# Reordering the feed-forward stage, its loads and layer norm 1 of a cross-attention kernel on eight cores

## The chip, the cores and the metric

One Trainium2 chip; the kernel runs as one program on eight cores, two batches to a core, without communication between them. The metric is the device time of one execution in microseconds (us), that of the slowest core. TensorE does matmuls and transposes into PSUM, VectorE and ScalarE elementwise work, GpSimd a few small operations, and the queue of SyncE (SP) issues all loads, in the order in which the program writes them.

## What is computed

All data are float32. For each of 16 batches (S = 112 query rows, E = 512, 375 keys):

```
xn  = layernorm(x)
Q, Kn, Vn = xn Wq' + bq, xn Wk' + bk, xn Wv' + bv
K, V = ctx with its last 112 rows replaced by Kn, Vn
x   = x + softmax(Q K' / sqrt(512) + mask) V
z   = layernorm(x)
w   = (q - 7.5) * scale            # 4-bit weights, a scale per 64 inputs
h   = relu(z w_up + b_up + z A_up B_up)          # H = 2048, LoRA rank 16
out = x + h w_down + b_down + h A_down B_down
```

## The kernel before, in words

Every engine has its own instruction queue, written out by hand, with semaphores between them; an engine that waits holds up everything behind the wait in its own queue. Both batches of a core (T = 224 rows) go through together where they can.

**Split precision.** Most products are made of operands split in two fp32r parts, high and low: ScalarE writes the high part (a rounded copy), VectorE subtracts it from the original for the low part, and TensorE does three passes (high by high, low by high, high by low).

**Attention.** Layer norm 1 (`ln_sums`, `ln_spread`, GpSimd's `inv_root`, `ln_apply`) gives `x_norm`; `x_transpose` and `x_high`/`x_low` give `xT`. `project` does K, then Q, with the weights in four slices k of 128 inputs: for each slice it waits for `wk_hi`, then `x_lo`, then `wk_lo`. wk comes in two loads of 512 KB (`W_PARTS`), wq and wv in one of 1 MB each. `keep_clock` issues matmuls on zeros whose result is not used; `WARM` says how many at each of five places. Scores, softmax, V product and attention follow, batch 0 ahead of batch 1; `attended(b, half)` adds the residual and takes the sums of layer norm 2, `y_apply(b)` normalises, and `z_transpose(b)`/`z_copy(b, half)` give zT.

**Feed-forward.** There are 16 hidden tiles n of 128 units. The integer weights (`q_raw`, up and down parts together) come in eight pairs of tiles, 1 MB each (`load_q(i)` is tiles 2i and 2i+1); the pair of tiles 0 and 1 in two halves. On VectorE `dequantise_up(n)` makes the up part of `w_real` for one tile, `dequantise_down(i)` the down part for the two tiles of pair i. `weights_high(n)` on ScalarE writes `w_hi`, `weights_low(n)` on VectorE writes `w_lo`. For tiles under `WHOLE` = 7 only the down part is split, and the up product is one plain float32 pass (`up(n)`, or `up_half(n, b)` for one batch); from tile 7 both parts are split, so that `weights_high(n)` waits for `dequantise_up(n)`, `weights_low(n)` for `weights_high(n)`, and `up(n)` for `weights_low(n)`. `lora_up(n)` closes the sum of a tile; `hidden(n)` on ScalarE applies the relu twice (high part and raw), and `hid_low(n)` on VectorE subtracts.

TensorE's loop, for n = 0 to 13, is `lora_down_a(n)`, `down(n, 0)`, `down(n, 1)`, then `up(n+3)` and `lora_up(n+3)`. VectorE's loop has `hid_low(n)` first; for n of 5 and more there follow

```
weights_low(n + 3)
dequantise_down(n // 2 + 2)     # even n only
dequantise_up(n + 5)
```

so that a tile is dequantised two steps ahead of its `weights_low`. ScalarE's loop has `hidden(n)`, then `weights_high(n + 3)`. At the end `lora_down_b(b)` closes the output sums of batch b, VectorE adds the residual (one add of 112x512 for each batch), and SP stores each batch.

## Time and profile before

| | us |
|---|---|
| runs shown | 102.33 and 110.37, median 106.35 |
| profiled execution | 102.42 |
| its span on the slowest core (core 0) | 100.6 |
| spans of the eight cores | 97.4 to 100.6 |
| TensorE busy, slowest core | 91.1 (91% of the span) |
| VectorE busy | 73.7 (73%) |
| ScalarE busy | 46.8 (47%) |
| DMA moved | 18.32 MB |

The span is from the first to the last instruction of a core; the 1.82 us between 102.42 and 100.6 lie around it. Busy shares are means over stages with different limits, so they don't say what holds the end; the chain of waits does, which goes back from the last instruction and names at each step what released it.

### The profile page before, as it was taken

To read this page: it belongs to the slowest core of one execution; us is meant where nothing else is said; L and a number is where in the kernel's file an instruction comes from. 1 tells how busy PE (TensorE), PEld (TensorE's weight loads), DVE (VectorE), ACT (ScalarE), POOL (GpSimd) and SP (SyncE) were. 2 spreads that over 40 slices of the span, in tenths; PEclk is the share of its full clock that TensorE was granted. 3 is DMA by queue.
4 is the path that set the end of the run, shared out by engine and by line. 5 is a ranking of instruction groups with operands and counts; after the bars stand their busy time and mean duration, and the time that the engine had idled before them with its cause. 6 is when DMAs were issued, how large, how long until landed. Compare 5 with 4: busy or idle time off the path is not lost.

```text
span 100.6 us, 1452 instructions; the slowest of 8 cores (97.4 to 100.6 us)
## 1 busy us (share of the span) xinstructions
PE 91.1 (91%) x545; PEld 74.5 (74%) x546; DVE 73.7 (73%) x126; ACT 46.8 (47%) x93; POOL 4.0 (4%) x14
## 2 busy tenths in 40 slices
PE   5973699999999999799999999969999999999950
PEld 2331699998885667679998897858878998888720
DVE  0564748736983557788899999989989898993350
ACT  5012936809624014038965418477293934933200
POOL 3050000000000020300000000000000000000000
PEclk9999859999999999999999999999999999999999
DMA  2979999999999999999999996200000000000014
GB/s 50 182 208 363 329 322 292 265 288 228 226 211 235 312 296 339 335 332 302 287 309 318 347 331 247 117 15 7 0 0 0 0 0 0 7 0 0 0 47 135
DMA packets 6614, 18.32 MB, mean 182 GB/s; under 512 B 688, under 2 KB 2192, under 8 KB 6224
## 3 DMA queue, kind: packets, MB, share of 16 engines
q1 hardware_dynamic: 6608, 18.24, 59.7%
q8 instruction: 4, 0.07, 0.3%
q14 instruction: 2, 0.02, 0.0%
HBM read 17.78 MB, written 0.46 MB: 181 GB/s over the span
## 4 chain that ended last, share of the span: by engine, by line
PE 64%; DVE 17%; DMA 8%; ACT 4%; issue 2%; SPq 1%; DVEq 0%; ACTq 0%
PE ps L851 15%; PE ps L731 12%; PE ps L825 11%; DMA wk_raw<-in_w_qkv 8%; PE ps L759 6%; PE ps L780 5%; DVE w_real L574 5%; PE ps L745 4%; DVE w_real L564 4%; DVE w_lo L581 3%; PE ps L798 3%; PE ps L843 3%; ACT w_hi L387 2%; DVE hidT L587 2%; PE ps L834 1%
## 5 line engine op out<-in xcount | busy, mean ns | idle before, releaser
L851 PE MATMUL ps<-w_hi,hidT 128*112 128x512 f32 x64 | 22.6, 394 | 0.0
L387 ACT ACTIVATE w_hi<-w_real 128x1024 fp32r<-128x1024 f32 (+1 forms) x16 | 13.6, 869 | 15.4 <-DVE w_real L574 13.0
L581 DVE TENSOR_TENSOR w_lo<-w_real,w_hi 128x1024 fp32r<-128x1024 f32 (+1 forms) x16 | 15.8, 989 | 1.8 <-ACT w_hi L387 1.6
L851 PEld LDWEIGHTS ps<-w_hi,hidT 128*112 128x112 f32 x64 | 11.1, 174 | 2.8
L825 PE MATMUL ps<-z_split,w_hi 128*128 128x224 f32 x72 | 12.6, 275 | 0.0
L851 PE MATMUL ps<-w_lo,hidT 128*112 128x512 f32 x32 | 12.6, 392 | 0.0
L825 PEld LDWEIGHTS ps<-z_split,w_hi 128*128 128x128 f32 x72 | 11.3, 191 | 1.3 <-issue 0.5
L564 DVE SCALAR_TENSOR_TENSOR w_real<-q_raw,scale_up_sb 128x512 f32<-128x512 int32 x16 | 10.9, 684 | 0.0
L825 PE MATMUL ps<-z_split,w_lo 128*128 128x224 f32 x36 | 9.9, 274 | 0.0
L574 DVE SCALAR_TENSOR_TENSOR w_real<-q_raw,scale_down_sb 128x1024 f32<-128x1024 int32 x8 | 9.8, 1220 | 0.0
L396 ACT ACTIVATE hidT<-ps,cols_sb 128x224 fp32r<-128x224 f32 x16 | 7.0, 441 | 3.3 <-PE ps L834 3.2
L817 PE MATMUL ps<-zT,w_real 128*128 128x224 f32 x40 | 8.5, 354 | 0.0
L708 PE MATMUL ps<-zeros 128*128 128x512 bf16 x19 | 7.0, 507 | 1.2 <-POOL zeros L303 1.1
L731 PE MATMUL ps<-xT,wk_hi 128*128 128x224 f32 x32 | 5.7, 320 | 2.5 <-ACT wk_hi L334 2.5
L817 PEld LDWEIGHTS ps<-zT,w_real 128*128 128x128 f32 x40 | 7.4, 189 | 0.5 <-issue 0.2
L587 DVE TENSOR_TENSOR hidT<-hid_raw,hidT 128x224 fp32r<-128x224 f32 x16 | 6.2, 387 | 2.0 <-ACT hid_raw L397 2.0
L731 PEld LDWEIGHTS ps<-xT,wk_hi 128*128 128x128 f32 x32 | 5.3, 239 | 3.0 <-issue 3.0
L397 ACT ACTIVATE hid_raw<-ps,cols_sb 128x224 f32<-128x224 f32 x16 | 7.1, 446 | 0.0
L825 PEld LDWEIGHTS ps<-z_split,w_lo 128*128 128x128 f32 x36 | 6.9, 192 | 0.0
L843 PE MATMUL ps<-hidT,lora_a_down 128*32 128x224 f32 x32 | 5.8, 269 | 1.0 <-DVE hidT L587 1.0
L851 PEld LDWEIGHTS ps<-w_lo,hidT 128*112 128x112 f32 x32 | 5.6, 175 | 1.0
L780 PE MATMUL ps<-v,pT 128*112 128x256 f32 (+1 forms) x18 | 5.9, 460 | 0.0
(89 smaller groups left out, 139.8 us busy)
## 6 DMA issues: line engine op xcount, KB each, us to landing
q_raw<-in_q_up_down SPq DMA_DIRECT2D x7, 1024.0 KB, 21.8
k_raw<-in_ctx_k SPq DMA_DIRECT2D x2, 528.0 KB, 13.5
wk_raw<-in_w_qkv SPq DMA_DIRECT2D x2, 512.0 KB, 8.8
wq_raw<-in_w_qkv SPq DMA_DIRECT2D x1, 1024.0 KB, 11.5
wv_raw<-in_w_qkv SPq DMA_DIRECT2D x1, 1024.0 KB, 12.7
v<-in_ctx_v SPq DMA_DIRECT2D x2, 512.0 KB, 11.6
q_raw<-in_q_up_down SPq DMA_DIRECT2D x2, 512.0 KB, 17.1
lora_raw<-in_lora SPq DMA_DIRECT2D x1, 1024.0 KB, 20.1
```

Of the source, the lines that this page charges most:

```text
L387: act.activation(w_part(0, n, part), w_real(n)[:, part, :], ACT.Copy).then_inc(w_hi, 1)
L397: act.activation(hid_raw[:, slot, :], ps[:, HID[slot], 0:T], ACT.Relu, bias=bias).then_inc(hid_hi, 1)
L564: dve.scalar_tensor_tensor(w_real(n)[:, 0, :].rearrange("p (k h) -> p k h", k=KT), q_raw(n)[:, 0, :].rearrange("p (k h) -> p k h", k=KT), ...
L574: dve.scalar_tensor_tensor(real[:, :, 1, :], raw_tile[:, :, 1, :], -ZERO_POINT, scale_down_sb[:].unsqueeze(1).broadcast_to([P, 2, E]), ALU ...
L581: dve.tensor_tensor(w_part(1, n, part), w_real(n)[:, part, :], raw(w_part(0, n, part)), ALU.subtract).then_inc(w_lo, 1)
L587: dve.tensor_tensor(hidT[1][:, slot, :], hid_raw[:, slot, :], raw(hidT[0][:, slot, :]), ALU.subtract).then_inc(hid_lo, 1)
L731: mm = pe.matmul(ps[:, banks[f], 0:T], w[i][:, k, f * P:(f + 1) * P], xT[j][:, k, :], start=(k == 0 and (i, j) == PASSES[0]), stop=(k == K ...
L780: mm = pe.matmul(ps[0:S, AV[b][half], 0:E // (b + 1)], pT[:, b, t * S:(t + 1) * S], v[:, b, t, part], start=(i == 0), stop=(i == VT - 1))
L817: pe.matmul(ps[:, HID[n % HID_SLOTS], 0:T], w_real(n)[:, 0, k * P:(k + 1) * P], zT[:, k, :], start=(k == 0), stop=False)
L825: pe.matmul(ps[:, HID[n % HID_SLOTS], 0:T], w_part(a, n, 0)[:, k * P:(k + 1) * P], z_split[b][:, k, :], start=(k == 0 and (a, b) == PASSES ...
L843: mm = pe.matmul(ps[0:2 * R, LORA_V, 0:T], a_both, hidT[b][:, n % HID_SLOTS, :], start=(n == 0 and b == 0), stop=(n == HT - 1 and b == 1))
L851: mm = pe.matmul(ps[0:S, ACC[b], :], hidT[a][:, n % HID_SLOTS, rows_of(b)], w_part(c, n, 1), start=(n == 0 and (a, c) == PASSES[0]), stop= ...
```

## The change

- **Loads.** wk comes in four loads of 256 KB. The scales of the up weights come in four loads of four tiles (before: 2, 6 and 8 tiles), the up LoRA factor in four parts and the down one by itself. Pair 1 of the integer weights (tiles 2 and 3, 1 MB) is issued directly behind the up half of pair 0, ahead of `scale_down`, the down half of pair 0 and `lora_raw` part 0; the value bias row is issued ahead of the second batch's keys.
- **Layer norm 1** is applied, transposed and copied in halves of 256 columns. The high part of wk slice 0 is copied by VectorE, ahead of `x_low`; K's passes start with the high by high passes of slices 0 and 1. `WARM` is 11, 1, 1, 2, 2 (before 12, 2, 2, 2, 2), and the fourth place is taken by up tile 2.
- **Up tile 2** is done in batch halves like tiles 0 and 1: its batch 0 half ahead of `z_transpose(1)`, its batch 1 half ahead of all three `lora_up`.
- **VectorE's order.** `dequantise_up(1)` goes ahead of `attended(1, 1)` and `dequantise_up(2)` directly behind it, `weights_low(1)` ahead of `hid_low(0)`. From n = 5 on the loop dequantises tile n + 3 and then does `weights_low(n + 3)`, with `dequantise_down` behind it.
- **ScalarE's order.** `b_up_high(0)` goes ahead of `z_copy(1, ...)`; from n = 4 on `weights_high(n + 2)` follows `hidden(n)` (before: n + 3).
- **The end.** The last down tile of batch 1 goes in two column halves to PSUM banks of their own; the sum of its other tiles is added while TensorE works on. Each half is added and stored by itself, the last one from ScalarE's queue.

```diff
-WARM = (12, 2, 2, 2, 2)
+WARM = (11, 1, 1, 2, 2)
-W_PARTS = (((0, 2), (2, 4)), ((0, 4),), ((0, 4),))
-SCALE_PARTS = ((0, 2), (2, HT // 2), (HT // 2, HT))
+W_PARTS = (((0, 1), (1, 2), (2, 3), (3, 4)), ((0, 4),), ((0, 4),))
+SCALE_PARTS = ((0, 4), (4, HT // 2), (HT // 2, 3 * HT // 4), (3 * HT // 4, HT))
@@ SyncE
             load_first_q(0, s_q_up)
+            load_q(1)
             sp.dma_start(scale_down_sb[:], scale_down).then_inc(s_scale_down, 16)
             load_first_q(1, s_q_down)
-            sp.dma_start(lora_raw[:, 0:LORA_PART], lora[:, 0:LORA_PART]).then_inc(s_lora[0], 16)
+            load_lora(0)
+            load_q(2)
             load_scale_up(1)
-            load_q(1)
-            load_q(2)
-            sp.dma_start(lora_raw[:, LORA_PART:LORA_A_UP], lora[:, LORA_PART:LORA_A_UP]).then_inc(s_lora[1], 16)
+            load_lora(1)
             load_q(3)
...
@@ ScalarE
-            x_high(0)
-            x_high(1)
-            for k in range(KT):
+            for b in range(NB):
+                for half in range(2):
+                    x_high(b, half)
+            for k in range(1, KT):
                 w_high(k, 0, s_wk, wk_raw, wk, 1.0, wk_hi)
...
+            b_up_high(0)
             for half in range(2):
                 z_copy(1, half)
-            act.wait_ge(s_lora[0], 16)
-            b_up_high(0)
...
-                    weights_high(6)
-                elif n > 3 and n + 3 < HT:
-                    weights_high(n + 3)
+                elif n > 3 and n + 2 < HT:
+                    weights_high(n + 2)
...
             stack_high(vl_stack, LORA_V, vl_hi)
+            act.wait_ge(out_done, 3)
+            act.dma_start(out[1, :, E // 2:E], y[0:S, 1, E // 2:E]).then_inc(s_out, 16)
@@ VectorE
+            dve.wait_ge(s_wk[0], 16)
+            dve.tensor_copy(wk[0][:, 0, :], wk_raw[:, 0, :]).then_inc(wk0_hi, 1)
             for b in range(NB):
                 x_low(b)
...
             dequantise_up(0)
+            dequantise_up(1)
             attended(1, 1)
-            dequantise_up(1)
+            dequantise_up(2)
             y_apply(1)
...
-            dequantise_up(2)
             weights_low(0)
+            weights_low(1)
             for n in range(HT):
                 hid_low(n)
                 if n == 0:
-                    weights_low(1)
                     dequantise_up(3)
...
                     dequantise_up(7)
+                elif n == 4:
                     weights_low(6)
-                elif n == 4:
                     weights_low(7)
-                    dequantise_down(4)
-                    dequantise_up(8)
-                    dequantise_up(9)
-                else:
-                    if n + 3 < HT:
-                        weights_low(n + 3)
-                    if n + 4 < HT and n % 2 == 0:
+                    b_low(lora_b_up, LORA_B_UP, 2, LORA_PART, b_up_hi, 3, b_up_lo)
+                elif n + 3 < HT:
+                    dequantise_up(n + 3)
+                    if n == 5:
+                        dequantise_down(4)
+                    weights_low(n + 3)
+                    if n % 2 == 0 and n + 4 < HT:
                         dequantise_down(n // 2 + 2)
-                    if n + 5 < HT:
-                        dequantise_up(n + 5)
...
@@ TensorE
+            project(K_NEW, wk, [(0, 0, 0), (1, 0, 0), (0, 0, 1), (0, 1, 0), (1, 0, 1), (1, 1, 0)] + by_k[6:],
+                    wk_ready, wk_lo, kproj)
...
             up_half(0, 0)
             up_half(1, 0)
-            keep_clock(WARM[3], IDLE[1])
+            up_half(2, 0)
             z_transpose(1)
             keep_clock(WARM[4], IDLE[1])
             u_half(1)
             up_half(0, 1)
             up_half(1, 1)
-            lora_up(0)
-            lora_up(1)
-            up(2)
-            lora_up(2)
+            up_half(2, 1)
+            for n in range(3):
+                lora_up(n)
...
-            for b in range(NB):
-                down(HT - 1, b)
-                lora_down_b(b)
+            last_down_lora_b(0, ACC[0], slice(0, E), False)
+            for half in range(2):
+                last_down_lora_b(1, ACC_LAST[half], cols_of(half), True)
```

`last_down_lora_b(b, bank, part, first)` does the three passes of down tile 15 for the columns `part` into `bank`, and the LoRA product behind them.

## Rows read from the trace of the kernel before

**Rows 1.** Spans and mean granted clock, cores 3 and 4.

```profile
core 3: 97.4 us, clock 0.998
core 4: 99.1 us, clock 1.000
```

**Rows 2.** Chain that ended last, core 0: start us, us, what.

```profile
1.65 8.45 DMA wk_raw<-in_w_qkv
...
10.89 12.58 PE ps L731 x96
```

**Rows 3.** Window 12 to 15 us, cores 0 and 4; PEclk third last.

```profile
12.00:15.00 3.00, 3.00 (x17) 3.00 (x16) 1.56 (x4) 1.41 (x3) 0.00 (x0) 0.51 1.02 320
...
12.00:15.00 3.00, 3.00 (x29) 3.00 (x29) 1.35 (x3) 1.09 (x4) 0.00 (x0) 1.00 1.03 323
```

**Rows 4.** Timeline, TensorE, first projection matmuls, cores 2 and 4: start, us.

```profile
10.78 1.12 PE L731 MATMUL ps<-xT,wk_hi 128*128 128x224 f32 x8 [2.10 <-ACT wk_hi L334]
...
10.96 1.12 PE L731 MATMUL ps<-xT,wk_hi 128*128 128x224 f32 x8 [2.18 <-ACT wk_hi L334]
```

**Rows 5.** Issue to landing: `q_raw` pair 1, core 0; `lora_raw` part 0, core 3.

```profile
L263 SPq DMA_DIRECT2D q_raw<-in_q_up_down x1: 1832/1832/1832, 26.0 to 26.0; - x1
...
DMA to landing us min/median/max: 16.6/16.6/16.6
...
L285 SPq DMA_DIRECT2D lora_raw<-in_lora x1: 1683/1683/1683, 20.0 to 20.0; - x1
...
DMA to landing us min/median/max: 17.6/17.6/17.6
```

**Rows 6.** Timeline, VectorE, core 0, before layer norm 2 of batch 1.

```profile
40.52 0.48 DVE L537 SCALAR_TENSOR_TENSOR y<-ps,inv_sum,x_in 112x256 f32<-112x256 f32 x1 [0.57 <-PE ps L780]
...
41.81 0.68 DVE L564 SCALAR_TENSOR_TENSOR w_real<-q_raw,scale_up_sb 128x512 f32<-128x512 int32 x1
```

**Rows 7.** Timeline, core 0, from the transposes of batch 1 to the loop.

```profile
44.36 0.61 ACT L374 ACTIVATE zT<-ps 128x224 f32<-128x224 f32 x2 [4.77 <-PE ps L789]
...
47.57 0.46 PE L834 MATMUL ps<-u_stack,lora_b_up 128*128 128x224 f32 x2
...
48.77 0.39 DVE L587 TENSOR_TENSOR hidT<-hid_raw,hidT 128x224 fp32r<-128x224 f32 x1 [0.41 <-ACT hid_raw L397]
...
49.54 0.37 PE L843 MATMUL ps<-hidT,lora_a_down 128*32 128x224 f32 x2
```

**Rows 8.** Timeline, VectorE and ScalarE, core 0, `weights_low(5)` to `hid_low(5)`.

```profile
60.49 0.69 DVE L581 TENSOR_TENSOR w_lo<-w_real,w_hi 128x512 fp32r<-128x512 f32 x1
61.09 0.68 DVE L564 SCALAR_TENSOR_TENSOR w_real<-q_raw,scale_up_sb 128x512 f32<-128x512 int32 x1
...
61.81 1.06 ACT L387 ACTIVATE w_hi<-w_real 128x1024 fp32r<-128x1024 f32 x1 [0.50 <-DVE w_real L564]
...
62.90 1.23 DVE L581 TENSOR_TENSOR w_lo<-w_real,w_hi 128x1024 fp32r<-128x1024 f32 x1 [0.22 <-ACT w_hi L387]
...
66.38 0.38 DVE L587 TENSOR_TENSOR hidT<-hid_raw,hidT 128x224 fp32r<-128x224 f32 x1
```

**Rows 9.** Timeline, VectorE, core 0, one step of the later loop, and `b_low`.

```profile
75.23 0.39 DVE L587 TENSOR_TENSOR hidT<-hid_raw,hidT 128x224 fp32r<-128x224 f32 x1
75.53 1.22 DVE L581 TENSOR_TENSOR w_lo<-w_real,w_hi 128x1024 fp32r<-128x1024 f32 x1
76.67 1.22 DVE L574 SCALAR_TENSOR_TENSOR w_real<-q_raw,scale_down_sb 128x1024 f32<-128x1024 int32 x1
...
80.96 0.69 DVE L594 TENSOR_TENSOR lora_b_up<-lora_raw,lora_b_up 64x512 fp32r<-64x512 f32 x1
```

**Rows 10.** Chain that ended last, core 0: two successive whole up tiles.

```profile
87.26 1.33 PE ps L825 x12
...
90.30 1.33 PE ps L825 x12
```

**Rows 11.** Timeline, VectorE, core 0, the last output add.

```profile
97.02 0.69 DVE L700 TENSOR_TENSOR y<-ps,y 112x512 f32<-112x512 f32 x1 [0.21 <-PE ps L861]
```

More of the change, by code:

```diff
@@ L248, in load_scale_up, with load_lora @@
                 sp.dma_start(scale_up_sb[:, part, :], scale_up[:, part, :]).then_inc(s_scale_up[i], 16)
+            def load_lora(i):
+                part = slice(i * LORA_PART, (i + 1) * LORA_PART)
+                sp.dma_start(lora_raw[:, part], lora[:, part]).then_inc(s_lora[i], 16)
             def load_first_q(which, done):
@@ L711, in x_transpose @@
             def x_transpose(b):
-                pe.wait_ge(norm, b + 1)
-                for k in range(KT):
-                    last = pe.transpose(ps[:, X_T[b], k * S:(k + 1) * S], x_norm[0:S, b, k * P:(k + 1) * P],
-                                        ident[0:S, 0:S])
-                last.then_inc(xt_t, 1)
-            def project(banks, w, high, low, done):
-                for k in range(KT):
-                    order = [(i, j, f) for i, j in PASSES for f in range(KT)]
-                    if k == KT - 1:
-                        order = [(i, j, f) for f in range(KT) for i, j in PASSES]
-                    pe.wait_ge(high, k + 1)
-                    for i, j, f in order:
-                        if (i, j, f) == (1, 0, 0):
-                            pe.wait_ge(low, k + 1)
-                        elif (i, j, f) == (0, 1, 0):
-                            pe.wait_ge(x_lo, NB)
-                        mm = pe.matmul(ps[:, banks[f], 0:T], w[i][:, k, f * P:(f + 1) * P], xT[j][:, k, :],
-                                       start=(k == 0 and (i, j) == PASSES[0]),
-                                       stop=(k == KT - 1 and (i, j) == PASSES[-1]))
-                        if k == KT - 1 and (i, j) == PASSES[-1]:
-                            mm.then_inc(done, 1)
@@ new lines, in x_transpose, with project @@
+                for half in range(2):
+                    pe.wait_ge(norm, 2 * b + half + 1)
+                    for k in range(KT // 2):
+                        at = half * E // 2 + k * P
+                        last = pe.transpose(ps[:, X_T[b][half], k * S:(k + 1) * S], x_norm[0:S, b, at:at + P],
+                                            ident[0:S, 0:S])
+                    last.then_inc(xt_t, 1)
+            def project(banks, w, steps, high, low, done):
+                order = [(k, i, j, f) for k, i, j in steps if k < KT - 1 for f in range(KT)]
+                order += [(k, i, j, f) for f in range(KT) for k, i, j in steps if k == KT - 1]
+                for n, (k, i, j, f) in enumerate(order):
+                    if f == 0 and (i, j) == (0, 0):
+                        high(k)
+                    elif f == 0 and i == 1:
+                        pe.wait_ge(low, k + 1)
+                    elif f == 0 and j == 1:
+                        pe.wait_ge(x_lo, NB)
+                    mm = pe.matmul(ps[:, banks[f], 0:T], w[i][:, k, f * P:(f + 1) * P], xT[j][:, k, :],
+                                   start=(k == 0 and (i, j) == PASSES[0]),
+                                   stop=(k == KT - 1 and (i, j) == PASSES[-1]))
+                    if k == KT - 1 and (i, j) == PASSES[-1]:
+                        mm.then_inc(done, 1)
@@ L785, in z_transpose @@
                 for half in range(2):
-                    pe.wait_ge(norm, NB + 2 * b + half + 1)
+                    pe.wait_ge(norm, 2 * NB + 2 * b + half + 1)
                     for k in range(KT // 2):
@@ L849, in down, with last_down_lora_b @@
                 pe.wait_ge(w_lo, n + 1)
+                last = n == HT - 2 and b == 1
                 for a, c in PASSES:
                     mm = pe.matmul(ps[0:S, ACC[b], :], hidT[a][:, n % HID_SLOTS, rows_of(b)], w_part(c, n, 1),
-                                   start=(n == 0 and (a, c) == PASSES[0]), stop=False)
+                                   start=(n == 0 and (a, c) == PASSES[0]), stop=(last and (a, c) == PASSES[-1]))
                 if b == NB - 1:
-                    mm.then_inc(down_done, 1)
-            def lora_down_b(b):
+                    mm.then_inc(acc_done if last else down_done, 1)
+            def last_down_lora_b(b, bank, part, first):
+                if b == 0:
+                    pe.wait_ge(w_lo, HT)
+                at = ps[0:S, bank, 0:part.stop - part.start]
+                for i, (a, c) in enumerate(PASSES):
+                    pe.matmul(at, hidT[a][:, (HT - 1) % HID_SLOTS, rows_of(b)], w_part(c, HT - 1, 1)[:, part],
+                              start=(first and i == 0), stop=False)
                 if b == 0:
@@ L860, in lora_down_b @@
                     pe.wait_ge(vl_lo, 2)
-                pe.matmul(ps[0:S, ACC[b], :], vl_stack[:, rows_of(b)], lora_b_down[:],
+                pe.matmul(at, vl_stack[:, rows_of(b)], lora_b_down[:, part],
                           start=False, stop=True).then_inc(acc_done, 1)
```

95 lines of the change are left out of this document (61 added, 34 removed).

## Prediction

> **What bounds the kernel now.** I read the spans of the cores first, then the chain of waits, then the timelines of the stages that the change touches, and last when each load lands.
>
> The eight cores don't end together: the slowest, core 0, has 100.6 us, core 4 has 99.1 and core 3 has 97.4 [rows 1]. Core 0 and core 4 start their projections at the same time, 10.89 and 10.96 us [rows 2, 4], and differ in one stretch: between 12 and 15 us core 0 has a granted clock of 0.51 (1.2 GHz, 17 matmuls), core 4 of 1.00 (2.4 GHz, 29 matmuls) [rows 3]. Twelve matmuls of 0.111 us (12 in 1.33 us, [rows 10]) are 1.3 us, the spans say 1.5. The chain on core 0 begins with the first wk load, which lands 8.45 us after its issue, at 10.10; then comes TensorE without a break to 40 us (its first 96 matmuls: [rows 2]).
>
> Around layer norm 2 of batch 1 the chain goes over VectorE; TensorE's loop begins at 49.54 [rows 7]. From there VectorE and TensorE are nearly equal: VectorE has hardly a gap until `hid_low(5)` at 66.38 [rows 8]. Later TensorE sets the pace, 3.04 us for each hidden tile (87.26 to 90.30 [rows 10]), while VectorE needs for two tiles two `hid_low` (0.30 each, 75.23 to 75.53), two whole `weights_low` (1.14, 75.53 to 76.67), one `dequantise_down` (1.14, as long as a whole `weights_low`: 1.22 each) [rows 9] and two `dequantise_up` (0.60 behind one another, 0.68 alone [rows 6]): 5.22 of 6.08 us. That margin of 0.86 us for two tiles is what the new order has to live on.
>
> **Part by part: the front.** The four wk loads move the same bytes. At the 363 GB/s of the page's fourth slice 256 KB are 0.7 us, so slice 0 lands at 9.4 by bytes; the bounds are no earlier at all, and half of the 8.45 us earlier. I take 0.7, since loads behind one another land by their bytes. VectorE's copy is between 0 and the 0.69 of an instruction of this width (64x512: [rows 9]), I take 0.6, so TensorE starts at about 10.1 with four matmuls. Then it waits: slice 1 ends where the first load ended, 10.10, and ScalarE's pass brings it to 10.85. The other 44 matmuls of K at 0.111 end at 15.7. Core 4 before: 10.96 + 48 x 0.111 = 16.3, so 0.6 is won. Core 0 wins that and, if its clock stays up, 1.5: 2.1 in all. VectorE's `x_low`, now queued behind its wait for wk, and `wk_lo` behind that, are done at 11.2 and 11.8; the passes that need them come at 11.3 and 11.8, so this costs about nothing, 0.4 if late. Halving layer norm 1 and fewer zero matmuls only lengthen an idle stretch: cost nothing, except for the clock.
>
> The clock: the gap ahead of the projections was 2.10 us on core 2, which fell to 1.2 GHz like core 0, and 2.18 us on core 4, which did not [rows 3, 4]. The new gap is 10.1 less 8.1, about 2.0, then a second one of 0.3. Both ends stay possible: 0, or 1.5. I take that it stays up, nearest to core 4's row, with little confidence.
>
> The Trainium skill ("DMA: Bandwidth & Descriptors", section "Bandwidth") says to batch transfers to 1 MiB or more, and gives 0.95 us for 64 KB against 6.15 for 1 MB. That speaks against four loads of 256 KB: by a straight line between the two they would take about 2.0 us each as an estimate, 8.0 in a row against 6.8 for two of 512 KB, and slice 3 would come about 1 us later; K's last slice is needed only at 14.4, so the sum would stay.
>
> **Loads behind.** Pair 1 landed at 26.0 + 16.6 = 42.6 [rows 5]; it now has 1,280 KB less ahead of it, at some 310 GB/s 4.1 us, so it is there at 38.5, before `dequantise_up(2)` wants it (41.81 [rows 6] less at most 2.1). What it was moved past comes later: `lora_raw` part 0 landed on core 3 at 37.6 [rows 5] and now has 1,152 KB more ahead: 41.4. ScalarE now waits for it ahead of `z_copy(1, ...)`, and its own pass is 0.6: 42.0. Core 3's transposes are done by 41.1 (core 0's 44.36 [rows 7] less 3.2), so `z_copy` is queued behind a late load there: about 1.25 us later than it could be. Core 0 is later in everything and escapes.
>
> **The start of the loop.** `dequantise_up(1)` (0.60) fits the 0.57 us in which VectorE waited before `attended(1, 1)`, and `dequantise_up(2)` takes the old place of 1, both hidden [rows 6]. Batch 0's half of up tile 2 runs where zero matmuls ran; the transposes come about 0.35 earlier. But batch 1's half (0.89) now stands ahead of `lora_up(0)`: 47.57 + 0.89 - 0.35 = 48.1. From `lora_up(0)` to `hid_low(0)` are 1.20 us, to the loop 1.97 [rows 7]. Those 1.97 were filled by the whole `up(2)`; now nothing fills them. The loop starts at 50.1 instead of 49.54, `hid_low(0)` at 49.3: half a us lost.
>
> **The loop.** `weights_low(1)` goes ahead of `hid_low(0)` and takes 0.60 (60.49 to 61.09 [rows 8]) out of the loop, so `weights_low(7)` starts at 62.90 + 0.5 - 0.6 = 62.8. From there to `hid_low(5)` were 3.48; without `dequantise_down(4)` and two `dequantise_up`, with one `b_low` of 0.70, it is 1.84: 64.65, that is 1.7 ahead of before. So far the new order wins.
>
> From n = 5 it loses. A whole tile passes VectorE, ScalarE, VectorE, and the new order puts `dequantise_up(n + 3)` directly ahead of `weights_low(n + 3)` in VectorE's queue, so that VectorE stands still for ScalarE's pass. Rows 8 show this hand-over once, for tile 7: `dequantise_up` 61.09, ScalarE 61.81 to 62.87, `weights_low` 62.90, 1.81 us from start to start. A step then is 0.30 + 1.81 + 1.14 = 3.25 us for odd n, with `dequantise_down` behind it 4.39 for even n; 7.64 for two tiles, where TensorE needs 6.08. Queued behind the standing `weights_low` are the next `dequantise_down`, `hid_low(n + 1)`, and with it `lora_down_a(n + 1)`. The steps: n = 5: 0.30 + 0.60 + 1.22 + 0.04 + 1.06 + 0.03 + 1.14 = 4.39 (there `dequantise_down(4)` comes first); 6: 4.39; 7: 3.25; 8: 4.39 + 0.70 for `b_low` = 5.09; 9: 3.25; 10: 4.39; 11: 3.25; 12, to the end of `weights_low(15)`: 0.30 + 1.81 + 1.23 = 3.34. Together 31.35 us, where eight of TensorE's steps are 24.3. From 64.65 this gives 96.0, and with 0.1 for the hand-over the last up tile starts at 96.1 instead of 90.30 [rows 10]: 5.8 later, the half us of the loop's start included. ScalarE could add to it if `hidden(n + 1)` were in the way of its pass (0.77 a time); its input is a step and more old by then, so I take 0.
>
> **The end.** TensorE computes the same columns. VectorE's last add is of 256 columns instead of 512, 0.69 [rows 11] against 0.48 [rows 6], and the last store is half as large: 0.3 less. The store on ScalarE's queue has no row: between 0.3 less and 0.6 more (one issue), I take 0 beside the above.
>
> **Sum.** Core 0: 100.6 - 2.1 + 5.8 - 0.3 = 104.0. Core 4: 99.1 - 0.6 + 5.8 - 0.3 = 104.0. Core 3: 97.4 + 1.25 + 5.8 - 0.3 = 104.2. The slowest, 104.2, and the 1.82 us around the span give **106.0**. All this is against the profiled execution of 102.42. The median shown, 106.35, is the middle of only two runs 8 us apart, and my number says nothing about standing still relative to it: like for like it is 3.5% slower.
>
> **Rivals.** (a) *The clock falls again*, on core 0 or 2, as in rows 3: 104.0 + 1.5 + 1.8 = 107.3. For it: the gap is as long as core 2's, with fewer matmuls ahead of it.
>
> (b) *The other side, faster*: VectorE's standing is covered because it is ahead of TensorE. It decides from a lead of 31.35 - 24.3 = 7.0 us at `hid_low(5)`. Then TensorE alone sets the loop: 50.1 + 4 x 3.21 + 9 x 3.04 = 90.3 for `lora_down_a(13)`, 91.6 before; with the front and the end 98.8. Against it: `weights_low(7)` is done at 64.0, TensorE wants it at 64.5, a lead of 0.5.
>
> (c) *Half of it*: VectorE gets through with half of the loss in the loop, because the passes overlap more than rows 8 show: 103.1, no measurable change.
>
> (d) *The waits bring the clock down in the loop*: TensorE would idle about 0.4 to 1.3 us in each of eight steps. A stretch like that of rows 3 costs 1.5, less the 0.8 that TensorE has to spare in a step, 0.7 in seven steps: 111. Against it: the page shows full clock through the waits before 66.8 us. The Trainium skill ("TensorE: Matmul & The Clock Gate", section "HAM oscillation") says that waits for data between groups of matmuls put the array back to half rate each time; it gives this case more than no chance.
>
> (e) *The four loads do nothing*: they land no sooner and the clock falls: 100.6 + 5.8 - 0.3 + 1.8 = 107.9.
>
> **How the numbers follow.** Forecast 0.43, (a) 0.27, (e) 0.10, (d) 0.04: slower, 0.84. (c) 0.07, (b) 0.09. A measurement of this kernel tells about 2% from no change. Range: from 104.3 (the loop costs 4.1 instead of 5.8) over (a) and (e) to 108.8 (with (e) and `hidden` in the way once); it leaves out (b), (c) and (d).
>
> **What would show it.** In the loop from n = 5, VectorE idle about 1.1 us before every whole `weights_low`, released by `w_hi`, and TensorE idle before the whole up tiles, with steps of 3.25 and 4.4 us in turn. First projection matmul at 10.1 and K done before 16 on even cores; `lora_down_a(0)` half a us later behind the transposes; on core 3 `b_up_high(0)` ahead of a late `z_copy`. I am wrong if VectorE shows no such idle time, or if the up tiles still come every 3.04 us.

## The result and the profile after

| | before | after |
|---|---|---|
| median, us (executions) | 110.41 (10; 102.33 to 111.26) | 109.62 (12; 109.28 to 110.5) |
| profiled execution | 102.42 | 109.60 |
| ratio after to before, 95% interval | | 1.0697 [1.0663, 1.0731] |

Seven of the ten executions of the kernel before took 110.2 to 111.3 us and are left out of the ratio as slow, while in every one of the kernel after some cores had a mean granted clock of 0.87 to 0.91, so the ratio is not wholly like with like. It puts the change 7.0% slower; e2 gives 7.1% between executions without that. Forecast were 106.0 us (3.5%), range 104.3 to 108.8: the direction was right, the size was half of what came, and the time lies outside the range.

Spans and granted clocks of four cores after, which answer to [rows 1]:

```profile
core 0: 105.3 us, clock 0.984
...
core 4: 107.8 us, clock 0.906
...
core 6: 103.9 us, clock 0.983
```

**The loop.** VectorE's largest group on core 0 (busy us, mean ns | idle time just before, and what ended it), first of after, then of before:

```profile
L603 DVE TENSOR_TENSOR w_lo<-w_real,w_hi 128x1024 fp32r<-128x1024 f32 (+1 forms) x16 | 15.8, 990 | 10.2 <-ACT w_hi L403 10.1
```

```profile
L581 DVE TENSOR_TENSOR w_lo<-w_real,w_hi 128x1024 fp32r<-128x1024 f32 (+1 forms) x16 | 15.8, 989 | 1.8 <-ACT w_hi L387 1.6
```

The work is the same, 15.8 us; what VectorE waits for ScalarE has gone from 1.6 to 10.1. One place where it happens, on VectorE and on ScalarE (start us, us, and in brackets the idle time of the engine just before and what ended it):

```profile
71.98 0.39 DVE L609 TENSOR_TENSOR hidT<-hid_raw,hidT 128x224 fp32r<-128x224 f32 x1
72.28 0.69 DVE L586 SCALAR_TENSOR_TENSOR w_real<-q_raw,scale_up_sb 128x512 f32<-128x512 int32 x1
74.14 1.23 DVE L603 TENSOR_TENSOR w_lo<-w_real,w_hi 128x1024 fp32r<-128x1024 f32 x1 [1.18 <-ACT w_hi L403]
75.28 0.39 DVE L609 TENSOR_TENSOR hidT<-hid_raw,hidT 128x224 fp32r<-128x224 f32 x1
...
73.05 1.06 ACT L403 ACTIVATE w_hi<-w_real 128x1024 fp32r<-128x1024 f32 x1 [2.39 <-DVE w_real L586]
```

ScalarE had itself stood for 2.39 us until `dequantise_up` gave it the tile at 73.02, so it was free: the two engines hand one tile back and forth and neither has other work queued in between. The step from one `hid_low` to the next is 3.30 us (71.98 to 75.28). The eight steps from `hid_low(5)` measured 4.47, 4.45, 3.30, 5.28, 3.31, 4.44, 3.31 and 3.39 us, where the prediction had 4.39, 4.39, 3.25, 5.09, 3.25, 4.39, 3.25 and 3.34: 31.95 against 31.35, and 31.93 to 31.96 on all eight cores. In the kernel before the same stretch took 22.0.

**The front.** TensorE on core 0 now starts its projections at 7.74 us, but Q only when ScalarE has the first slice of wq, which landed at 14.0; and batch 1's scores wait for the keys:

```profile
7.74 0.71 PE L760 MATMUL ps<-xT,wk_hi 128*128 128x224 f32 x4
...
14.67 1.15 PE L760 MATMUL ps<-xT,wq_hi 128*128 128x224 f32 x8 [0.85 <-ACT wq_hi L349]
...
26.66 1.63 PE L781 MATMUL ps<-kT,qT 128*112 128x376 f32 x8 [1.18 <-ACT kT L369]
...
25.53 1.08 ACT L369 ACTIVATE kT<-k_raw 128x1056 fp32r<-128x1056 f32 x1 [2.79 <-DMA k_raw<-in_ctx_k]
```

The keys of batch 1 were issued at 9.1 us instead of 7.6 and took 16.4 us instead of 14.6 to land: at 25.5 instead of 22.2. Ahead of them stand two more wk issues and the row of value biases, 224 KB. Core 4 has the same wait (0.9), and later the one for `lora_raw` part 0, seen in its chain and on ScalarE:

```profile
25.82 17.25 DMA lora_raw<-in_lora
43.10 0.63 ACT lora_b_up L385
```

```profile
43.10 0.63 ACT L385 ACTIVATE lora_b_up<-lora_raw 128x512 fp32r<-128x512 f32 x1 [4.25 <-DMA lora_raw<-in_lora]
43.64 0.58 ACT L390 ACTIVATE zT<-ps 128x224 f32<-128x224 f32 x2
```

Core 1 shows the third thing, a fallen clock. The page's row of granted clock (40 slices of its span), and windows of its front (clock third from last):

```profile
PEclk9997559999999999999999999967999999999999
```

```profile
8.00:11.00 3.00, 1.04 (x5) 1.07 (x6) 1.61 (x4) 0.94 (x2) 0.00 (x0) 0.71 1.02 397
11.00:14.00 3.00, 3.00 (x16) 3.00 (x16) 2.28 (x4) 1.01 (x3) 0.00 (x0) 0.50 0.94 294
```

TensorE idled for 2.18 us before 9.96 us, then ran at 0.50 (1.2 GHz); its Q began at 18.31, against 14.67 on core 0. So each core pays in the front for something, but not the same thing. The fall in slices 27 and 28 of that row is the loop's: TensorE waits 2.00 us for `w_lo(8)`, once, and is at half rate for 3.4 us afterwards, on six of the eight cores:

```profile
69.84 0.46 PE L861 MATMUL ps<-z_split,w_hi 128*128 128x224 f32 x2 [2.00 <-DVE w_lo L603]
```

Since VectorE sets the pace there, it costs nothing. Below, a core has fallen in the front when its granted clock is 0.50 somewhere between 7 and 22 us.

**The tail.** From about 54 us cores 4 and 5 have a granted clock of 0.81, the others 1.00. From the end of `weights_low(15)` to the end of the span core 4 needs 11.47 us and core 0 10.29. The slowest core without this, core 1 (front fallen), has a span of 107.4, so of these 1.2 us the kernel's own time carries only about 0.4.

### The profile page after: what moved, and what is told of

It is laid out like the page before. It is cut to its first block, busy times and chain, and to the rows that moved or that the text cites. A ratio compares the mean times of both kernels' runs of the same rounds, so it can differ in the third digit from the quotient of the medians.

```text
span 107.8 us, 1486 instructions; the slowest of 8 cores (103.9 to 107.8 us)
## 1 busy us (share of the span) xinstructions
PE 96.5 (89%) x553; PEld 79.1 (73%) x553; DVE 75.0 (70%) x131; ACT 47.1 (44%) x94; POOL 3.9 (4%) x14
## 4 chain that ended last, share of the span: by engine, by line
PE 33%; SPq 22%; DMA 16%; DVE 11%; ACT 8%; issue 6%; ACTq 0%
DMA lora_raw<-in_lora 16%; PE ps L888 13%; PE ps L853 7%; ACT w_hi L403 6%; PE ps L861 5%; DVE w_lo L603 4%; SPq L291 4%; SPq L242 4%; DVE w_real L596 3%; SPq L247 3%; SPq L234 3%; PE ps L834 3%; SPq L239 2%; PE ps L879 2%; SPq L258 2%
## 5 line engine op out<-in xcount | busy, mean ns | idle before, releaser
L603 DVE TENSOR_TENSOR w_lo<-w_real,w_hi 128x1024 fp32r<-128x1024 f32 (+1 forms) x16 | 15.8, 990 | 10.2 <-ACT w_hi L403 10.1
L861 PE MATMUL ps<-z_split,w_hi 128*128 128x224 f32 x72 | 15.0, 307 | 1.9 <-DVE w_lo L603 1.9
L861 PEld LDWEIGHTS ps<-z_split,w_hi 128*128 128x128 f32 x72 | 13.2, 222 | 4.2 <-ACT hid_raw L413 3.3
L888 PEld LDWEIGHTS ps<-w_hi,hidT 128*112 128x112 f32 x60 | 11.9, 198 | 2.7
L861 PE MATMUL ps<-z_split,w_lo 128*128 128x224 f32 x36 | 11.0, 305 | 0.0
L861 PEld LDWEIGHTS ps<-z_split,w_lo 128*128 128x128 f32 x36 | 8.0, 223 | 0.0
L853 PE MATMUL ps<-zT,w_real 128*128 128x224 f32 x32 | 7.7, 390 | 0.0
L853 PEld LDWEIGHTS ps<-zT,w_real 128*128 128x128 f32 x32 | 6.8, 213 | 0.5
L736 PE MATMUL ps<-zeros 128*128 128x512 bf16 x15 | 6.0, 547 | 1.1 <-POOL zeros L317 1.1
L781 PE MATMUL ps<-kT,qT 128*112 128x376 f32 x24 | 5.1, 349 | 0.9 <-ACT kT L369 0.9
L834 PE MATMUL ps<-zT,w_real 128*128 128x112 f32 x48 | 5.9, 279 | 0.0
```

The costliest lines, as they stand in the source:

```text
L603: dve.tensor_tensor(w_part(1, n, part), w_real(n)[:, part, :], raw(w_part(0, n, part)), ALU.subtract).then_inc(w_lo, 1)
L834: pe.matmul(ps[:, HID[n], rows_of(b)], w_real(n)[:, 0, k * P:(k + 1) * P], zT[:, k, rows_of(b)], start=(k == 0 and b == 0), stop=False)
L853: pe.matmul(ps[:, HID[n % HID_SLOTS], 0:T], w_real(n)[:, 0, k * P:(k + 1) * P], zT[:, k, :], start=(k == 0), stop=False)
L861: pe.matmul(ps[:, HID[n % HID_SLOTS], 0:T], w_part(a, n, 0)[:, k * P:(k + 1) * P], z_split[b][:, k, :], start=(k == 0 and (a, b) == PASSES ...
L888: mm = pe.matmul(ps[0:S, ACC[b], :], hidT[a][:, n % HID_SLOTS, rows_of(b)], w_part(c, n, 1), start=(n == 0 and (a, c) == PASSES[0]), stop= ...
```

## The experiments

Each was timed beside the kernel before on its own chip. That kernel scatters there by itself: by the clocks and spans of their cores, executions in which none falls in the front take 100.3 to 101.0 us, those in which one does about 102.2. The base of the ratios of e2 to e4 is the former (100.4 us), that of the later ones holds some or all of the latter, so the medians stand beside the ratios.

| kernel | median us | before, median | ratio [95%] |
|---|---|---|---|
| e1_old_loop | 101.85 | 101.96 | - |
| e2_only_loop | 107.58 | 101.96 | 1.0714 [1.0675, 1.0752] |
| e3_one_ahead | 105.2 | 101.96 | 1.0458 [1.0364, 1.0552] |
| e4_back_b_up | 101.17 | 101.96 | 1.0042 [0.9996, 1.0088] |
| e5_rows_back | 102.29 | 102.32 | 1.0082 [1.0011, 1.0153] |
| e7_old_scalar | 109.03 | 102.32 | 1.0692 [1.059, 1.0793] |
| e8_two_wk | 102.67 | 102.32 | 1.0105 [1.0002, 1.0208] |
| e9_best | 101.41 | 102.32 | 1.005 [0.9975, 1.0124] |
| e10_bridge | 99.18 | 102.27 | - |
| e11_bridge_more | 98.87 | 102.27 | - |
| e12_before_bridge | 100.47 | 102.27 | - |
| e13_after_bridge | 107.96 | 102.35 | 1.0543 [1.0405, 1.0681] |
| e14_loop_left | 108.1 | 102.35 | - |
| e15_bridge_two_wk | 100.68 | 102.35 | - |
| e16_bridge_halves | 99.92 | 102.3 | 0.9793 [0.9742, 0.9845] |
| e17_bridge_again | 99.08 | 102.3 | 0.9725 [0.9665, 0.9785] |

### The loop: e1, e2, e7, e3

**e1_old_loop**: VectorE's and ScalarE's loops of before, all else as changed.

```diff
-                elif n + 3 < HT:
-                    dequantise_up(n + 3)
-                    ...
-                    weights_low(n + 3)
+                else:
+                    weights_low(n + 3)
+                    ...
+                    dequantise_up(n + 5)
```

> The changed kernel with the later part of VectorE's and ScalarE's loops as before (dequantise_up two tiles ahead of weights_low, weights_high(n + 3) at step n). Theory A (VectorE stands still for ScalarE's pass because it dequantises a tile directly ahead of its weights_low): from lada start to end, that is from the first lora_down_a to the end of the span, 51 us as before instead of 57; VectorE idle before w_lo under 0.4 us a time; slowest core near 99 to 101, time 101 to 103. Theory B (late transfers and the start of the loop cost the time): that stretch stays near 57 and the time above 106.

Measured: 22.0 us from `hid_low(5)` to the end of `weights_low(15)` on all cores, 50.3 to 50.4 from `lora_down_a(0)` to the end (57.2 to 57.3 in the changed kernel at full clock), and VectorE waits 1.8 us in all for ScalarE ahead of `w_lo`. The time is level with before: its executions all have a fallen core, 101.7 to 102.7 us against about 102.2.

**e2_only_loop**: the mirror image, before with only these lines of the change.

> The kernel before with nothing changed but the order of VectorE's and ScalarE's loops from n = 3 on. Theory A: first lora_down_a to the end grows from 51 to 57 us, time near 108, VectorE idle about 1.1 us before each of the eight whole weights_low. Theory B: within 1 us of the kernel before, 102 to 104.

Measured: 31.93 to 31.95 us on all cores, 58.0 to 58.1 from `lora_down_a(0)` to the end, and VectorE's wait on core 0:

```profile
L582 DVE TENSOR_TENSOR w_lo<-w_real,w_hi 128x1024 fp32r<-128x1024 f32 (+1 forms) x16 | 15.8, 990 | 9.9 <-ACT w_hi L387 9.8
```

The ratio, 1.0714, sets three executions whose slowest cores have 105.7 to 105.8 us (a fallen one has 107.0 to 109.0 in the profiled execution, 110.81 us) against executions of before in which none falls: 107.5 against 100.4 us. Beside the median of before, 101.96, it is 5.5%. So the loop's order alone makes the whole 7%; what the rest of the change makes together, e1 and e4 put at about nothing.

**e7_old_scalar**: the changed kernel with ScalarE's old order, tile n + 3 behind `hidden(n)`.

```diff
-                elif n > 3 and n + 2 < HT:
-                    weights_high(n + 2)
+                elif n > 3 and n + 3 < HT:
+                    weights_high(n + 3)
```

> The changed kernel with ScalarE's loop in the old order (the pass over tile n + 3 behind hidden tile n instead of tile n + 2), VectorE's as in the change. Theory A (VectorE stands because its own queue has dequantise_up(n + 3) directly ahead of weights_low(n + 3), ScalarE being free): nothing changes, from hid_low(5) to the end of weights_low(15) 31.95 us within 0.3, and 7% over the kernel before. Rival B (ScalarE's new place for its pass is what VectorE waits for): most of the 9.9 us between 31.95 and 22.0 comes back, the time is within 2% of before.

Measured: 32.0 us on all cores, and the same idle time as in the changed kernel to the digit (core 0):

```profile
L602 DVE TENSOR_TENSOR w_lo<-w_real,w_hi 128x1024 fp32r<-128x1024 f32 (+1 forms) x16 | 15.8, 990 | 10.2 <-ACT w_hi L403 10.1
```

Rival B is out: the releaser is ScalarE, the cause is VectorE's own order. TensorE waits 2.0 us in this loop too, on six cores, but only on one of them did the granted clock fall to 0.50; on core 1 it stayed up (start and wait; then a window, clock third from last):

```profile
66.86 0.46 PE L860 MATMUL ps<-z_split,w_hi 128*128 128x224 f32 x2 [2.00 <-DVE w_lo L602]
```

```profile
67.00:70.00 3.00, 3.00 (x21) 2.46 (x21) 1.83 (x4) 1.73 (x3) 0.00 (x0) 1.00 0.00 0
```

**e3_one_ahead**: `dequantise_up` one tile ahead, behind `weights_low`.

```diff
+                    weights_low(n + 3)
-                    dequantise_up(n + 3)
-                    weights_low(n + 3)
+                    dequantise_up(n + 4)
```

> The changed kernel, but from n = 4 on VectorE dequantises tile n + 4 behind weights_low(n + 3), one tile ahead. Theory A: for two tiles 0.3 + 1.14 + 0.6 + 1.14 + 0.3 + 1.14 + 0.6 and one wait of 0.8 us, 6.0 in all, just under TensorE's 6.08, so first lora_down_a to the end is 51 to 52.5 us and the time 101.5 to 104. If the number of instructions or their durations were the cause and not their order, it stays at 57. Theory B: 57 and over 106.

Measured: 54.3 to 54.5 us from `lora_down_a(0)` to the end, not 51 to 52.5; the direction held, the size did not. VectorE on core 0 shows why:

```profile
74.01 0.69 DVE L586 SCALAR_TENSOR_TENSOR w_real<-q_raw,scale_up_sb 128x512 f32<-128x512 int32 x1
74.61 0.39 DVE L609 TENSOR_TENSOR hidT<-hid_raw,hidT 128x224 fp32r<-128x224 f32 x1
75.87 1.23 DVE L603 TENSOR_TENSOR w_lo<-w_real,w_hi 128x1024 fp32r<-128x1024 f32 x1 [0.87 <-ACT w_hi L403]
```

One ahead in tiles is only one `hid_low` ahead in the queue, 0.30 us of cover, so that 0.87 of the 1.18 stays; in all 7.2 us before `weights_low` instead of 10.1. The lead that counts is the work that stands between the two instructions, not the tile's number. In the order of before ScalarE gets its input a whole step earlier.

### The front's loads: e4, e5

The *front* is all that comes ahead of the loop. **e4_back_b_up** is e1 with `b_up_high(0)` behind `z_copy(1, ...)` again.

> As the first of these four (old loop), and b_up_high(0) behind z_copy(1, ...) again on ScalarE. Theory A alone: as the first within 0.3 us. Theory B's share, the late LoRA part ahead of z_copy: on cores where it lands after 41.5 us, z_copy(1, 0) comes up to 1.2 us earlier (as on core 4 of the changed kernel, where the wait is 0.8) and the slowest core gains 0.3 to 0.8.

Measured: 6.24 us from the second transpose to `lora_down_a(0)` on all eight cores; the changed kernel had 6.59 on core 4, so the late `lora_raw` costs 0.35 there. Half of the cores in this kernel still have a fallen clock in front, and core 5, without one, needs 16.62 from its first score matmul to the first transpose of layer norm 2 instead of 14.83: the late keys.

**e5_rows_back** is e4 with the bias row loaded behind the first v load again.

> The changed kernel with the loop of before and lora_b_up(0) behind z_copy, and now also the value bias row loaded where it was, behind the first v load. Theory K (the front's gain is lost because the keys of batch 1 land late, moved back by the 224 KB of bias rows ahead of them and by two more wk issues): keys of batch 1 land about 0.7 to 1.5 us earlier than in the same kernel without this move, on the cores where the first score matmul waited for them; from the first score matmul to the first transpose of layer norm 2 are 14.83 us on all cores (the kernel without the move had 14.84 on four cores, 15.12 on two and 16.62 on core 5); time 0.99 to 1.00 of the kernel before. Rival: the bias rows cost nothing there, the distance of core 5 stays above 15.5 and the time stays at 1.00 or above.

Measured: keys of batch 1 at 22.2 to 23.0 us on cores 0, 2 and 5 (23.1 to 25.7 in e4), the distance 14.83 to 15.00 on all cores. So the 224 KB moved ahead did hold up the keys. The time doesn't show it, 102.29 us: its slowest core, 2, has a fallen clock (0.966, span 100.4), while the cores at full clock end at 96.8 to 97.5.

### The clock ahead of the projections: e8 to e15

**e8_two_wk** is e5 with wk in two loads.

> As e5_rows_back, with wk in two loads of 512 KB as before (slice 0 still copied on VectorE, K's passes in the new order). Theory S (the split into four loads is what brings the start of the projection forward): the first projection matmul comes 0.7 to 2.5 us later than in e5_rows_back, 9.5 to 11 us; wq lands 0.5 us earlier (two issues fewer), so the start of the Q projection moves by less than 0.5; time within 0.5% of e5_rows_back, since Q waits for wq in both. Rival: with two loads the gap ahead of the projection brings the clock down on more cores and the time is 1 to 1.5% above e5_rows_back.

Measured: the projection starts at 8.0 to 8.6 us on four cores and at 10.3 to 10.8 on the others, and those four all fall (spans 99.6 to 100.3, the rest 96.8 to 97.3). The cores at full clock thus end at the same in both, with two loads and with four (e5: 96.8 to 97.5). **e9_best** is e5 with up tile 2 whole, as before.

> As e5_rows_back, with up tile 2 whole and zero matmuls in its place as before. Batch 1's half of up tile 2 (0.89 us) no longer stands between the transposes and lora_up(0), and the whole tile fills the 1.97 us in which the loop waits for hid_low(0): from the second transpose to lora_down_a(0) 5.6 us instead of 6.24. That transposes come 0.35 later makes 0.3 us less in all: 0.3% under e5_rows_back. Rival: the halves are equal in cost (the 0.66 more behind the transposes was what the 0.39 ahead of them and the end won back), and the two kernels cannot be told apart.

Measured: 5.71 us behind the second transpose instead of 6.24, as forecast, and again three cores fallen, the slowest at 100.6.

At this point 80 fronts of one core each had been profiled (before, after and eight kernels). The gap here is TensorE's idle time just before its first projection matmul, as in [rows 4]. Where it was 0.16 us or less, 1 of 31 fell, and that one only at 16.95 us, behind a wait of 1.75 us for wq; where it was 0.26 to 2.58 us, 29 of 49. Of gaps under 1.3 us 5 of 19 ended in a fall, of longer ones 24 of 30. Two gaps of nearly the same width stand on either side, those of cores 2 and 4 of before [rows 4], of which one fell and one did not: the gap doesn't decide a single case, but it goes with the odds. That led to three kernels which fill the gap with zero matmuls.

```diff
-WARM = (11, 1, 1, 2, 2)
+WARM = (11, 1, 5, 2, 2)      # e10, from e9
+WARM = (13, 2, 8, 2, 2)      # e11, from e9
-WARM = (12, 2, 2, 2, 2)
+WARM = (12, 2, 8, 2, 2)      # e12, from before
```

> As e9_best, with 5 zero matmuls instead of 1 between the transposes of layer norm 1 and the first projection matmul (4 more of 0.22 us: 0.9 us of the gap filled). Theory C (what decides the slowest core is whether its granted clock falls to 0.51 around the gap ahead of the projections; so far no core whose projection starts within 0.3 us of the transposes fell at once, and of those with a gap over 0.9 us about half did): fewer cores fall, at most one of eight with a slice under 0.8 instead of three, the slowest span comes down from 100.6 towards 98.5, time 0.98 of the kernel before; the early cores lose at most 0.3, as their Q projection waits for wq at 14.5 us anyway. Rival: the fall doesn't depend on the gap, three cores fall as before, and the time is that of e9_best or 0.5 us more.

> As e10_bridge, with 13, 2 and 8 zero matmuls ahead of, between and behind the transposes (the kernel before has 12, 2, 2). Theory C: no core falls; the projection starts at 9.6 us or later on every core, which costs the early cores about 0.5 to 0.8 us behind wq; slowest span 98, time 0.97 to 0.98 of the kernel before. Rival: cores still fall, and the time is 0.5 to 1 us above e9_best.

> The kernel before with 8 zero matmuls instead of 2 between the transposes and the first projection matmul, nothing else. Theory C: the cores with the late wk load (projection from 10.8 us) no longer fall, the slowest span goes from 100.6 to 99.1, time 0.985 of the kernel before; the even cores' start of the projection is unmoved, the odd cores' 0.2 us later. Rival: no difference that can be measured (ratio within 0.995 to 1.005).

Measured: e10 99.18 us with one fallen core, e11 98.87 with none, e12 100.47 with none. TensorE on core 6 of e12, whose first slice comes as late as core 0's in the kernel before (10.53 against 10.89 us):

```profile
8.09 1.89 PE L708 MATMUL ps<-zeros 128*128 128x512 bf16 x8
10.53 1.12 PE L731 MATMUL ps<-xT,wk_hi 128*128 128x224 f32 x8 [0.55 <-ACT wk_hi L334]
```

It stands for 0.55 us where core 2 of before stood for 2.10 [rows 4], and its clock stays up.

Core 2 of e9 and of e11, granted clock over the span:

```profile
PEclk9996559999999999999999999999999999999999
```

```profile
PEclk9999999999999999999999999999999999999999
```

In the 64 fronts of all kernels with a bridge (e10 to e17) one fell, in e10 with its shorter bridge; of the 56 with eight zero matmuls none. Theory C holds as far as the filled gap goes. Seven of the 64 still stood for 0.59 to 0.98 us, and none of these fell; whether the shorter gap or the longer run of matmuls ahead of it keeps the clock up, no run takes apart. e12 takes 1.8 us off the median of before with six instructions that compute nothing; the one execution of before there in which no core falls is as fast as it (100.38).

What is left of the forecast's miss once the clock in front is held: **e13_after_bridge** is the changed kernel with (13, 2, 8), **e14_loop_left** that with both moves of e5.

> The changed kernel with 13, 2 and 8 zero matmuls around the transposes of layer norm 1 instead of 11, 1 and 1, nothing else. Its loop keeps its price (57.2 us from lora_down_a(0) to the end), late keys of batch 1 and the late part 0 of lora_raw stay. Theory C+K (the forecast's front was missed by the fallen clock on some cores and by late keys on others, which add up over the cores and not on one): no core's clock falls ahead of 15 us, z_transpose(1) comes at 40.4 to 42.8, the late ones by the keys; slowest span 105.5 to 106.5, ratio 1.045 to 1.06 (the change: 1.07). Rival: the clock in front had no part in what the forecast missed, the ratio stays within 0.5% of 1.07.

> As e13_after_bridge, and lora_b_up(0) behind z_copy and the bias row behind the first v load. Nothing is left of the front's misses but the loop: lora_down_a(0) at 46.8 to 48.0 on all cores (e11_bridge_more had 46.1 to 47.2, and the halves of up tile 2 cost 0.75 there), 57.2 behind it: slowest span 104.9, time 106.7, ratio 1.04 to 1.05. If theory K is wrong and the keys had no part, it is equal to e13_after_bridge.

Measured: e13 1.0543 and 107.96 us, spans 104.6 to 106.3. No core falls. But its two slowest cores, 6 and 7 (106.3 and 106.1), have a clock of 0.81 from 18 to 33 us, and cores 0 to 3 for 4.7 us, while none has it in the tail; so the pair of e13 and the changed kernel does not price the falls in front by itself. Core 4 waits for the keys with the clock at 1.00; on e14 the wait is gone, but there all of cores 4 to 7 have a clock of 0.81 from about 18 to 34 us and are late by as much (16.2 to 16.3 us from the first score to the transpose). The same stretch of each, core 4 (start and wait; then a window of e14):

```profile
27.31 1.63 PE L781 MATMUL ps<-kT,qT 128*112 128x376 f32 x8 [1.16 <-ACT kT L369]
```

```profile
20.00:25.00 5.00, 5.00 (x28) 4.39 (x28) 3.85 (x6) 4.46 (x7) 0.00 (x0) 0.81 0.97 274
```

So e14's expectation is met by its cores 0 to 3 in span (104.8 to 105.2, forecast 104.9) and missed by the kernel, 108.1: the loss came back in another form. What the keys are worth in time was therefore not shown with this pair. It was not these kernels alone: the executions of before on the same chip have in most cases mean clocks of 0.97 on cores 4 to 7 and of 0.99 on cores 0 to 3, about what 15.1 and 4.7 us at 0.81 make over such a span (an estimate, (1 - 0.81) x 15.1 / 98 = 0.03). Why the chip did it is open.

**e15_bridge_two_wk** is e11 with wk in two loads.

> As e11_bridge_more, with wk in two loads as before. Theory D (once the clock is held up, the start of the projection by four loads is worth nothing, since the Q projection waits for wq): time within 0.5% of e11_bridge_more, 0.965 to 0.972 of the kernel before. Rival: four loads are worth what they bring forward, slice 0 lands 1 us later and so does the end, 0.98.

Measured: 100.68 us, with the same 0.81 on cores 4 to 7. Its cores 0 to 3, lightly touched by it, have 96.2 to 97.8 us where e11 has 96.2 to 97.4. That agrees with theory D, four loads being worth nothing once the clock is held, but isn't a clean proof of it.

### Best version: e16, e17

**e16_bridge_halves** is e5 with (13, 2, 8, 2, 2), **e17_bridge_again** the kernel of e11.

> As e11_bridge_more, but with up tile 2 in batch halves as in the change. With the clock held up on both, what the halves cost stands by itself: 0.22 more between the transposes, 0.53 more behind them, so lora_down_a(0) 0.4 to 0.75 us later and the time 0.4 to 0.7 us above e17_bridge_again. Rival: VectorE's start of the loop hides it, the two are equal within 0.2 us.

> The kernel of e11_bridge_more again, beside e16_bridge_halves and with more rounds against the kernel before: 98.3 to 99.3 us; below the fastest runs of the kernel before (100.3 to 100.5) by 1.5%, below its median by 3.3%. Rival: that was this chip's hour, and the ratio's interval holds 1.

Measured on one chip: 99.92 and 99.08 us. Up tile 2 in halves costs 0.8 us of the median, a little more than was expected (0.4 to 0.7); from the first transpose of layer norm 2 to `lora_down_a(0)` it is 11.67 (5.43 + 6.24) against 10.92 (5.21 + 5.71), which is 0.75, the upper end of what was expected there. e17 is the fastest kernel here, 0.9725 [0.9665, 0.9785] of before and by the two ratios about 9% under the change.

## Why the forecast missed

Forecast and measured times on cores 0 and 4, of the three that the sum was made for, in us:

| | core 0: forecast | measured | core 4: forecast | measured |
|---|---|---|---|---|
| `lora_down_a(0)` | 48.0 | 48.09 | 47.95 | 49.42 |
| `hid_low(5)` | 62.55 | 63.06 | 62.5 | 64.38 |
| end of `weights_low(15)` | 93.9 | 95.01 | 93.85 | 96.33 |
| span | 104.0 | 105.3 | 104.0 | 107.8 |

Core 3, for which 104.2 was forecast and with it the time, had 105.9: its front fell (0.50 from 10.7 us on, for 3.4 us), and the 1.25 us for a late `z_copy` did not come, as `lora_raw` part 0 landed at 40.5 instead of 41.4, ahead of its transposes of batch 1 at 42.4, late by that fall.

**Right: the loop's mechanism.** That VectorE stands for ScalarE because `dequantise_up(n + 3)` is directly ahead of `weights_low(n + 3)`, and the step lengths. e1, e2 and e7 show it from three sides. The size was 0.6 short over eight steps: 0.05 to 0.08 us a step, and 0.19 where `b_low` comes in.

**Right by its pieces, and by luck in its sum: the start.** Measured from the second transpose, the loop starts after 6.24 us instead of 5.58, while the transposes come 0.39 closer to the first (forecast 0.35). e16 against e17 gives the halves' price at 0.75. But `lora_down_a(0)` to `hid_low(5)` took 14.97 on core 0 where the forecast had 14.55, 0.29 of it ahead of `weights_low(7)`; no run takes that apart. And that core 0 reached the loop at 48.09 against 48.0 is luck: its Q began 1.2 us earlier than forecast (14.67 us; before it was 17.95, less 2.1 is 15.85), and the wait for the keys, which the forecast did not have, took 1.46 back (16.29 us from the first score matmul to the first transpose of layer norm 2, against 14.83).

**Right: pieces.** The end is 0.3 shorter at full clock (11.8 to 11.9 in e1 against 12.2). Pair 1 of the integer weights landed in time, at 35.4 us on core 0 (forecast 38.5). The late `lora_raw` part 0 does catch `z_copy`, for 0.35 on core 4, not 1.25 on core 3.

**The step that failed: "Core 4: 99.1 - 0.6 + 5.8 - 0.3 = 104.0", with its counterpart "if its clock stays up" on core 0.** Three terms of it:

- *The front's 0.6.* The first slice landed at 6.2 to 6.6 us on cores 0 and 4, not at 9.4, and the projection started 2.4 to 3.2 us earlier instead of 0.8; core 4's Q, waiting for wq, only 0.44 (15.95 against 16.39). That is near to the 0.6. But then the keys took 1.16 back (15.99 us from the first score matmul to the first transpose of layer norm 2, against 14.83). The prediction followed pair 1, the LoRA parts and the queue behind them, but not `rows_sb` being moved past `load_kctx(1)` and the two extra issues ahead of it: 224 KB and 1.5 us of issue, written in the diff. With the late LoRA part these made 1.5 us on core 4.
- *The clock of the front was put on one core.* Core 0 kept it, as forecast, but not across the gap of about 2.0 us that the forecast had: its first slice came early and it had no gap. The forecast's alternative (a) gave the fall to "core 0 or 2"; it came on 1, 3 and 5. The chance belongs to the slowest of eight: with 29 of 49 gaps ending in a fall, some core of eight falls more often than not, in 9 of the 14 executions of before beside e1 to e4. What a fall costs shows on core 1: 8.35 us from the first projection matmul to Q, against 5.43 on core 4 of before, and a span of 107.4, which alone would give 109.2.
- *The tail.* Cores 4 and 5 ran it at 0.81, which adds 1.2 on them, and 0.4 to the kernel, as core 1 was next with 107.4. The prediction had no term for a clock between the two levels; the profile of before shows none.

Sum on core 4: 1.5 (front) + 0.4 (to `hid_low(5)`) + 0.6 (eight steps) + 1.3 (tail) = 3.8, the miss of its span. With core 4's keys and tail as forecast, core 1 would still have put the time above the range of 104.3 to 108.8.

**The rivals.** (a), 107.3: its fall is real, though on other cores. By their numbers alone (d), 111, and (e), 107.9, lie nearer to 109.6, for reasons that did not hold. (b) and (c) are refuted by e2. (d) came once instead of in eight steps, and cost nothing: half rate went with the wait of 2.00 us for `w_lo(8)` on six cores, while the later waits, 1.33 us at most on core 1, were followed by none (PEclk row above). Nor did it follow each wait of 2.0 us: in e2 on five of eight cores, in e7 on one of six. The Trainium skill ("TensorE: Matmul & The Clock Gate", section "HAM oscillation") describes a return to half rate at every wait for data, in a kernel whose waits are longer than these (3 to 5 us); for part of the 2.0 us waits the trace agrees, for the others and the shorter ones not. (e) was wrong in that the loads land sooner, and right in that it is worth nothing where the clock stays up (e8 against e5).

**When the first slice lands.** It comes early or late, and on which cores changes from one execution to the next. With two loads (e8) it landed at 6.9 to 7.9 us on four cores and at 9.7 to 10.2 on the other four, with four (e5) at 6.0 to 6.6 and at 8.6 to 9.5. So the split brings it forward by about 0.8 to 1.1 us, early with early and late with late, close to the 0.7 that was taken; the rest of core 0's 3.2 us was that it happened to be early. The Trainium skill ("DMA: Bandwidth & Descriptors", section "Bandwidth") speaks for large transfers; the estimate made from it, about 2.0 us a slice, is not borne out: the four slices landed at 6.3, 7.0, 8.4 and 10.3 on e5's core 0 and at 9.5, 10.2, 10.8 and 11.4 on its core 4.

## What to carry to other kernels

When an item passes between two engines, count the work that stands between producer and consumer in the waiting engine's own queue; where it is shorter than the partner's pass (here 1.06 us, 1.18 of standing) the queue stands, however many tiles "ahead" the loop's index says. Price a front on every core and take the slowest: each load that another is moved past belongs on the list, down to the smallest, and a gap ahead of the first long run of matmuls is a chance of half rate on each core. Filling that gap with zero matmuls was the cheapest gain here (e12), while the first wk slice brought forward was worth nothing on cores at full clock (e8 against e5), as Q still waited for wq.

## What the runs showed of the hardware

- A granted clock of 0.50 in the front goes with what TensorE did just before: 1 of 31 fronts with a gap of 0.16 us or less, 29 of 49 with one of 0.26 us or more, 1 of 64 with zero matmuls in the gap. A fall costs a core between 1.6 and 3.2 us: from the first projection matmul to Q are 7.06 us on core 0 of before, with one stretch of 3.4 us at 0.50, against 5.43 on core 4, and 9.07 on core 4 of e9, with 6.8 us at 0.50, against 5.83 on core 5.
- In the loop, waits of TensorE of the same length, 2.0 us, went with a fall to 0.50 on six of six cores of after, five of eight of e2 and one of six of e7.
- There is a third value, 0.81, which came on pairs or dies, not on single cores, in these traces: from 54 us on in after (cores 4 and 5), for 15.1 us from about 18 on in e13 (cores 6 and 7) and on a whole die in e14 and e15, and for 4.1 to 4.7 us on the other die in all three. A 512-column matmul in the tail then takes 434 ns by its mean on core 4 of after, 393 on core 0 (97 to 104 us). What brings it on was not found.
- With an engine other than TensorE setting the pace, neither cost anything here: the half-rate stretch in the loop of after changed nothing between `hid_low(5)` and `weights_low(15)` (31.93 to 31.96 us on all cores, at 0.81 or 1.00 alike).
